# Two attention passes of a graph network: the product of a chunk and its addition, one position later

## The edit

In both passes TensorE's product for a chunk comes one position later (at position n it takes chunk n - 2) and VectorE's addition too (at position n it adds chunk n - 3). The weighting and everything else keep their positions. The last product and addition that have no position left follow behind the loop.

```diff
 # Attend.vector
-                if n >= 2:
-                    add(n - 2)
+                if n >= 3:
+                    add(n - 3)
...
-        add(NCH - 2)
-        add(NCH - 1)
+        for n in range(NCH - 3, NCH):
+            add(n)
 # Attend.tensor
-                if n >= 1:
-                    total(n - 1)
+                if n >= 2:
+                    total(n - 2)
...
+        total(NCH - 2)
         total(NCH - 1)
```

## What the kernel has to compute

```python
score = jnp.sum(q_att[etype, col_idx] * k[row_idx], axis=-1) * (relation_pri[etype] / SQRT_DK)
m = jax.ops.segment_max(score, col_idx, num_segments=n)
ex = jnp.exp(score - m[col_idx])
denom = jax.ops.segment_sum(ex, col_idx, num_segments=n)
agg = jax.ops.segment_sum((ex / denom[col_idx])[..., None] * msg_edge, col_idx, num_segments=n)
```

## Where the time went without the edit

| | before |
|---|---|
| time, median of 3 runs | 4286.82 us |
| time of the profiled execution | 4273.44 us |
| its span | 4271.3 us |
| PE busy | 2862.1 us (67%) |
| VectorE (DVE) busy | 2679.1 us (63%) |
| ScalarE (ACT) busy | 1752.2 us (41%) |
| GpSimd (POOL) busy | 2210.6 us (52%) |
| weightings of the first pass, first to last start | 1834.3 to 2511.3 us |
| weightings of the second pass, first to last start | 2770.3 to 3445.6 us |

### Its profile

How to read it: one execution, slowest core, us unless ns; L and a number is a source line. 1 busy time by engine, 2 the same in 40 slices (tenths; PEclk the granted TensorE clock), 3 DMA queues, 4 the chain that set the end, 5 groups by cost and what they waited for, 6 DMA issues and landing times. The chain is left out here.

```text
span 4271.3 us, 58885 instructions
## 1 busy us (share of the span) xinstructions
PE 2862.1 (67%) x14713; PEld 1825.7 (43%) x14713; DVE 2679.1 (63%) x7573; ACT 1752.2 (41%) x5626; POOL 2210.6 (52%) x2237
## 2 busy tenths in 40 slices
PE   2324305888888669478878879488888888555552
PEld 1312103444446545245445546266666653333331
DVE  9636704777775355278888864288888865343435
ACT  0001102555553235157666641166667654222222
POOL 1777775666663343345555500355565501667663
PEclk9956556999999779778888889699999999566666
DMA  4213315766762077846666621466666625333333
GB/s 142 93 36 100 103 49 159 206 205 203 207 205 39 19 239 319 313 143 186 182 181 179 184 60 57 147 185 185 186 190 188 162 77 205 94 92 94 90 93 76
DMA packets 249678, 627.35 MB, mean 147 GB/s; under 512 B 64455, under 2 KB 113298, under 8 KB 242194
## 3 DMA queue, kind: packets, MB, share of 16 engines
q0 software_dynamic: 140432, 454.83, 36.7%
q1 hardware_dynamic: 108930, 168.78, 12.0%
HBM read 500.75 MB, written 122.68 MB: 146 GB/s over the span
## 5 line engine op out<-in xcount | busy, mean ns | idle before, releaser
L1785 POOL DMA_INDIRECT a_rows<-table,met x568 | 550.9, 970 | 665.7 <-POOLq L2885 244.1
L3209 POOL DMA_INDIRECT rows_in<-table,met x416 | 416.4, 1001 | 395.0 <-SPq L3263 215.8
L1117 POOL DMA_INDIRECT rows_in<-table,met x416 | 407.5, 980 | 231.7 <-PE ps L1201 109.6
L3232 PE MATMUL ps<-rows_in,hot_w 128*128 128x256 f32 x832 | 334.2, 545 | 278.5 <-issue 131.1
L634 POOL DMA_INDIRECT records<-rec,rows x391 | 420.3, 1075 | 154.0 <-issue 118.0
L3260 DVE TENSOR_TENSOR acc<-acc,ps 128x256 f32 x416 | 174.7, 420 | 365.7 <-remote 192.2
L3232 PEld LDWEIGHTS ps<-rows_in,hot_w 128*128 128x128 f32 x832 | 195.8, 261 | 417.3 <-issue 250.7
L2245 PE MATMUL ps<-a_rows,a_hot 128*128 128x260 f32 x1136 | 327.1, 414 | 35.0 <-DVE acc L2251 20.9
L1785 POOL DMA_INDIRECT xs<-table,met x264 | 255.5, 968 | 176.9 <-PE ps L2245 62.9
L2251 DVE TENSOR_TENSOR acc<-acc,ps 128x520 f32 x416 | 287.5, 691 | 94.2 <-PE ps L2245 76.0
L3221 ACT ACTIVATE hot_w<-hot,met 128x128 f32<-128x128 f32 x416 | 160.1, 399 | 450.8 <-remote 206.3
(11 more groups left out here) (457 smaller groups left out, 6298.9 us busy)
## 6 DMA issues: line engine op xcount, KB each, us to landing
a_dst_row<-slot_rows SPq DMA_DIRECT2D x104, 256.0 KB
table<-stage SPq DMA_DIRECT2D x25, 1024.0 KB, 3.8
dst_row<-slot_rows SPq DMA_DIRECT2D x52, 256.0 KB
rows_in<-table,met POOLq DMA_INDIRECT x832
by_dst<-lo_rows SPq DMA_DIRECT2D x24, 512.0 KB
by_dst<-dst_rows SPq DMA_DIRECT2D x24, 512.0 KB
a_rows<-table,met POOLq DMA_INDIRECT x568
table<-stage SPq DMA_DIRECT2D x25, 260.0 KB, 2.0
```

The costliest lines, as they stand in the source:

```text
L1117: e.indirect_dma_start(self.rows[:, n % self.RING, 0:2 * D], None, self.table, bass.IndirectOffsetOnAxis(ap=self.b.met[:, n, R_SRC:R_SRC + ...
L1785: e.indirect_dma_start(self.row(n, 0, self.width), None, self.table, bass.IndirectOffsetOnAxis(ap=b.met[:, n, self.word:self.word + 1], ax ...
L3209: e.indirect_dma_start(self.rows[:, n % self.RING, :], None, self.table, bass.IndirectOffsetOnAxis(ap=self.b.met[:, n, R_REL:R_REL + 1], a ...
L3232: e.matmul(b.ps[:, n % self.BANKS, 0:D], self.hot_w[:, n % GRP_H, :], self.rows[:, n % self.RING, :], start=True, stop=True).then_inc(self ...
```

## A guess before measuring

No engine was taken as full; VectorE and TensorE set the pace in turns. Of 15.6 us of weighting waits 8 us would be saved, less 1 to 2 us of draining: 6 to 7 us less, 4280 us, range 4245 to 4303 us.

## Measured

Change in run time: +0.57%.

The kernel after the change took 4320.32 us, the median of 35 runs (4299.83 to 4338.35), and the kernel before it 4296.86 us (4274.5 to 4322.09, 35 runs): ratio 1.0057, 95% interval 1.0045 to 1.0069. It is slower by about 24 us, where 6 to 7 us less had been forecast. On the chip of the first four experiments 8 of the 24 runs of the kernel before were in a slower state of the chip; they are left out of the ratios and of the median given there, 4368.34 us.

What follows compares the result with a forecast made beforehand.

Steps and rivals of the forecast that it cites:

- The distance from product to addition: Both attention passes: product and addition move together, so this distance stays; only weighting to product grows, by one position.
- the gathers: Both passes: their ring is released one position later, which its 36 slots should hide at about 1.6 us a chunk.
- The price put on the draining: Behind each pass's loop one chunk more drains, at most a product and an addition: 1 to 2 us over both passes.
- within 1%: Whole kernel: a time within 1% of the one before was given a chance of 0.79.
- the larger waits stay: Both passes: TensorE's 62.6 us of waits for VectorE's additions and VectorE's 64.4 us for second-pass products remain.
- 62.6 us of waits for additions ahead of products: TensorE's waits for VectorE's additions, 19.6 + 11.8 + 20.9 + 10.3 us, expected to stay.
- The 64.4 us of VectorE's waits for products: VectorE's second-pass waits for TensorE's products, expected to stay; if mostly passed on from late weightings, 4235 us.
- the gain, 8 us out of 15.6 us of TensorE's waits for weightings: Both passes: half of TensorE's idle time ended by weightings, 15.6 us, was estimated to reach the end.
- The rival that was named: Later release of row buffers and one-hot matrices delays a gather or ScalarE's copy: 4335 us; slower by over 1%: chance 0.08.

Runs made afterwards that it cites:

- the first four experiments: Kernel after with an added wait for the next weighting, 0.995, or one pause per first-pass window, 1.0143; kernel before with later row-buffer release, 0.9948; a signal-only kernel.

## Afterwards

### Why the prediction was wrong

The prediction was 4280 us, 6 to 7 us less than before. The time was 4320.32 us beside 4296.86 us, slower by 0.57% and beyond the range. Of the 40 us between forecast and time, 10 us lie in the base, which was 4286.82 us from 3 runs, and 30 us in the change.

**The main cause.** The kernel is slower because its second attention pass grew, from 678.2 to 697.4 us, and on a second chip from 679.9 to 704.3 us. All five traces with product and addition one position later have 695.7 to 713.7 us in that pass, and the three with the old order have 670.8 to 679.9 us. VectorE, which adds the products, does the same work there and stands idle for longer: 111.7 us before and 133.8 us after, 115.4 and 140.8 us on the second chip. At the same time TensorE spends more of the pass at 1.2 GHz, half of its full clock: its granted clock was 0.96 before and 0.92 after, on the second chip 0.97 and 0.92, and its unchanged matmuls were busy for 8.9 and 13.2 us more.

How far the clock is the cause of the longer pass, and not its companion, is shown in part. For it speaks that windows of 16 chunks with full clock are as long as before, within 0.2 us, while 17 of 25 were such windows before and 7 after, on the second chip 17 and 3, and the others take about 28 us. One run tried it: with 32.7 us of useless matmuls added to the second pass of the kernel after, the pass went from 704.3 to 695.7 us at a clock that rose from 0.92 to 0.94, and the whole kernel stood at a ratio of 0.9998 to the kernel before. That is one trace on each side, with 697.4 us in another trace of the kernel after. Against it speaks the first pass, below.

What is shown is the step ahead of it, that waits of TensorE take its clock down. With one wait added in each window of the first pass, TensorE's idle stretches of over 1 us went from 18.1 to 108.0 us in that pass, the clock from 0.91 to 0.79, and the pass from 687.9 to 778.2 us. The change itself moved such long waits: in the first pass from 37.8 to 18.1 us, with the clock rising from 0.85 to 0.91, and in the second from 49.0 to 62.1 us, with the clock falling; on the second chip from 39.8 to 19.6 us and from 58.2 to 74.7 us. In the second pass the clock fell 11 times before and 17 times after, on the second chip 7 and 25 times. One of these falls, in the kernel after, came at 2982.1 us, right behind 4.00 us of which TensorE was busy for 2.36, where it is busy for 0.84 of the pass. The Trainium skill, TensorE: Matmul & The Clock Gate, section A second HAM failure mode: psum-queue depth-cycling, describes another kernel in which TensorE pauses briefly between groups of matmuls so often that its clock swings between two levels. The trace agrees that it swings: the windows shown above have 0.80 to 1.00 from one to the next.

**Late signals** are part of VectorE's waiting, but not what sets the two kernels apart. 10.6 us of its waits ahead of additions in the second pass of the kernel after ended long after the records say that the product was done, and 32.5 us on the second chip; but the old order with row buffers released one chunk later has 8.2 us of them in the shortest second pass of all.

**The first pass.** Nothing is left of it. It took 678.7 and 689.3 us before, and 687.9 and 681.6 us after, although its clock rose from 0.85 to 0.91 and 0.92. Its time at half clock fell from 8.0 to 4.9 us in a window, and from 8.2 to 4.4 us on the second chip. At the 0.4 us of window for each us at half clock that the second pass shows, that would be some 30 to 40 us less; the pass did not get them. So either half clock costs hardly anything there, or the new order costs as much as the clock gives back. In the first pair of traces the time at the start of a window, where VectorE waits for the fetch, grew by 1.3 us, and the steps of the running maximum became 0.9 us faster; in the second pair by 0.3 and 0.5 us.

**What the prediction had right.** The distance from product to addition stayed, and the gathers were no trouble: with the release of row buffers alone made one chunk later, both passes together took 1364.5 us, where the kernel before took 1356.9 and 1369.1 us. The price put on the draining was small and is not seen. That the result would lie within 1% was right too, but by the wrong steps.

**The step that failed** is the sentence that the larger waits stay. It took the waits between VectorE and TensorE as fixed, because the distances between product, addition and buffer are unchanged in positions. On VectorE's side they rose: its idle time ahead of the additions of the second pass went from 85.8 to 98.1 us, and on the second chip from 86.5 to 103.9 us. With the rest of its idle time the rise is 22.1 and 25.4 us, as much as the pass grew by (19.2 and 24.4 us). Positions are an order and not a time. On TensorE's side the count that the prediction used, 62.6 us of waits for additions ahead of products, was a poor base: it became 100.5 us in one pair of traces, but a second trace of the same kernel before has 92.4 us and one of the kernel after 101.5 us. The 64.4 us of VectorE's waits for products covered 550 us of the second pass; the whole pass had 76.0 us.

The second fault is a missing term: the sum had no price for TensorE's clock. The stretches read ahead of the forecast had 0.86 and 0.96, so the second pass had a clock to lose, and the trace of the kernel before had windows of 25.2 us at full clock and 30.3 us at 0.83 side by side in it. The third is the gain, 8 us out of 15.6 us of TensorE's waits for weightings: they became 10.1 us in the first pair, but 11.3 and 12.5 us in the second, and no part of the gain is seen. The rival that was named, 1 us lost in each of 52 windows, was near in size (0.74 us in each of the 26 windows of the second pass), but it had the gathers and the one-hot matrices as its reason; added to the forecast of 4280 us it gives 4332 us, not 4335.

**What stays open.** Why the later order gives TensorE longer waits in the second pass and shorter ones in the first, and how much of the lost time the clock itself costs. It is not the coupling to ScalarE's weightings (with it put back, the second pass took 706.2 us at 0.92) and not the release of row buffers (670.8 us at 0.98). With the product alone moved and the addition left where it was, TensorE's waits for product buffers fell to 12.0 us in 550 us of the second pass, but other waits took their place, the clock there was 0.91, the pass took 757.5 us and the kernel was 4.57% slower; so those waits are not needed for a low clock, and at nearly the same clock the order alone can make the pass 50 us longer. The later release of the one-hot matrices was not tried. And the size depends on the chip or the day: 1.0057 (1.0045 to 1.0069) over 35 runs, 1.0013 (0.9987 to 1.0039) on the one chip where both traces were taken again.

### What to carry to other kernels

- Where two engines take turns and both are busy for over 80% of a pass, cut the trace at a point that recurs (one per window), and sort the windows by granted clock. If the windows at full clock are as long as before, look at the number of windows that lose the clock. Then test the price of the clock on another pass before you believe it: here the windows of the first pass had 3 to 4 us less at half clock and were 0.4 us longer in one pair of traces and 0.3 us shorter in the other.
- More slack between two engines removes only the wait that it is put into. Ask where the freed engine stands next, and count its long waits apart from their sum: TensorE's idle time grew by 10 to 14 us in both passes, but the clock fell only in the pass where the long waits grew.
- Take each trace twice before a wait is called changed. TensorE's waits for additions were 62.6 and 92.4 us in two traces of the same kernel, a step as large as the one first put down to the change. Before a single trace is compared with another, look at a stage that the change can't touch. Here such a stage differed by more than the effect (1771.2 to 1833.0 us for the same code).

### What the runs showed of the hardware

- A signal from TensorE can reach VectorE microseconds after the recorded end of its matmul. Without traffic it took 37 to 39 ns in 144 of 144 trials. With gathers of 128 rows of 2 KB running and ScalarE at work it took up to 8.9 us, and again 37 to 39 ns as soon as the gathers ended, although ScalarE was at work for 53 us more. In the kernel itself such a wait shows as "remote" behind an instruction that is long done: 3.21 us at 2091.00 us of the trace of the kernel after. The Trainium skill, Perfetto Trace Analysis, section Tensor Engine Instruction (MATMUL, LD_WEIGHTS), says that the recorded end of a matmul is worked out and not observed, and that the signal is sent only once PSUM has acknowledged all bytes. The trace agrees that the two can differ; that the gap can be microseconds is this case's measurement.
- In the second pass a window of 16 chunks was 0.34 to 0.47 us longer for each us at half clock (lines through the windows of four traces, two of each kernel); in the first pass the same lines give 0.03 to 0.23 us. The second pass has TensorE busy for 0.82 to 0.85 of its time, the first for 0.79 to 0.81.
- One more wait in each window of TensorE's queue cost 3.5 us in each window, with the clock falling from 0.91 to 0.79.
- The granted clock of the first pass went with TensorE's idle stretches of over 1 us and not with its idle time as a whole. They were 17.6 to 23.0 us at 0.91 to 0.92, 37.8 to 43.2 us at 0.85, 108.0 us at 0.79 and 140.9 us at 0.76; its whole idle time was 132.0 us at 0.85 and 146.2 us at 0.91. 1 us is a cut for counting and not a limit that was measured.
